# All projections first, then attention core, output product and adapters in one loop

**Profiler page.** How to read it: one execution, slowest core, us unless ns; L and a number is a source line. 1 busy time by engine, 2 the same in 40 slices (tenths; PEclk the granted TensorE clock), 3 DMA queues, 4 the chain that set the end, 5 groups by cost and what they waited for, 6 DMA issues and landing times. The chain is left out here.

```text
span 1451.2 us, 20581 instructions
## 1 busy us (share of the span) xinstructions
PE 1245.5 (86%) x6331; PEld 876.9 (60%) x6331; DVE 856.0 (59%) x1771; ACT 569.8 (39%) x1720; POOL 542.8 (37%) x557
## 2 busy tenths in 40 slices
PE   1278739999999999999986999999848996499998
PEld 1136636666666666666653878878623453388887
DVE  7979966656655565556654343343386856744442
ACT  3366543566666566655666211111113223000000
POOL 5506635333333333333335221221177743222221
PEclk8668769999999999999997999999959998699999
DMA  4037843200000000000034110010040000011111
GB/s 98 30 106 233 264 146 94 81 1 0 0 0 0 0 0 0 0 0 0 0 76 86 30 43 29 29 43 29 14 160 0 1 1 0 15 44 43 43 43 58
DMA packets 81015, 66.80 MB, mean 46 GB/s; under 512 B 25418, under 2 KB 69580, under 8 KB 80852
## 3 DMA queue, kind: packets, MB, share of 16 engines
q1 hardware_dynamic: 80980, 66.38, 15.1%
HBM read 45.39 MB, written 20.97 MB: 46 GB/s over the span
## 5 line engine op out<-in xcount | busy, mean ns | idle before, releaser
L616 POOL TENSOR_TENSOR pr<-pr,rsum 128x512 f32<-128x512 f32 x128 | 140.5, 1098 | 286.5 <-DVE rsum L705 286.5
L783 PE MATMUL ps<-whi,xhi 128*128 128x512 f32 x384 | 204.7, 533 | 2.0 <-DVE xlo L686 2.0
L888 ACT ACTIVATE pr<-ps,mx 128x128 f32<-128x128 f32 x512 | 180.7, 366 | 62.3 <-DVE mx L701 62.2
L697 DVE TENSOR_TENSOR ps<-ps,mask 128x512 f32<-128x512 f32 x128 | 89.4, 699 | 122.0 <-PE ps L794 121.7
L785 PE MATMUL ps<-whi,xlo 128*128 128x512 f32 x384 | 151.5, 395 | 0.0
L784 PE MATMUL ps<-wlo,xhi 128*128 128x512 f32 x384 | 151.5, 394 | 0.0
L794 PE MATMUL ps<-kT,qT 128*128 128x512 f32 x256 | 135.0, 619 | 3.9 <-ACT pr L888 2.4
L895 ACT ACTIVATE pT<-ps 128x512 f32<-128x512 f32 x128 | 76.7, 599 | 111.6 <-PE ps L800 111.6
L1121 PE MATMUL ps<-wohi,ohi 128*128 128x512 f32 x256 | 110.9, 433 | 8.8 <-DVE wolo L995 8.8
L1003 POOL TENSOR_TENSOR olo<-H,ohi 128x512 fp32r<-128x512 f32 x32 | 41.0, 1284 | 178.3 <-ACT ohi L1178 178.3
L888 ACT ACTIVATION_READ_ACCUMULATOR pr<-ps,mx 128x1 f32 x512 | 104.6, 204 | 0.0
(11 more groups left out here) (296 smaller groups left out, 2568.0 us busy)
## 6 DMA issues: line engine op xcount, KB each, us to landing
s4d_out<-X SPq DMA_DIRECT2D x16, 512.0 KB, 3.2
H<-s4d_out SPq DMA_DIRECT2D x16, 512.0 KB, 4.0
h<-s4d_out SPq DMA_DIRECT2D x16, 512.0 KB, 3.9
out<-work SPq DMA_DIRECT2D x16, 512.0 KB, 2.6
basis<-in_basis SPq DMA_DIRECT2D x8, 512.0 KB, 3.3
wb<-in_L_ffn_W_base SPq DMA_DIRECT2D x16, 256.0 KB
weff_out<-wst SPq DMA_DIRECT2D x16, 256.0 KB, 2.6
H<-in_L_attn_Wq SPq DMA_DIRECT2D x8, 512.0 KB, 4.2
```

Of the source, the lines that this page charges most:

```text
L616: G.tensor_tensor(tile, tile, rsum[:, g % 2, :].unsqueeze(2).to_broadcast([P, 4, T]), ALU.mult).then_inc(s_pn, 1)
L783: M(out, xhi[:, k, :], whi[:, k, n], start=(k == 0), stop=False)
L888: last = A(pr[:, g % 2, j, :], ps[:, B_S + g % 2, j * T:(j + 1) * T], ACT.Exp, bias=mx[:, g % 2, j:j + 1], scale=SCALE, accum_out=rsum[:, ...
```

**Timings so far.**

| | before |
|---|---|
| median of 3 runs | 1465.87 us (1454.05 to 1466.48) |
| the profiled execution: its time, its span | 1452.94 us, 1451.2 us |
| mean granted TensorE clock (share of full speed) | 0.927 |
| PE busy | 1245.5 us (86%) |
| DVE busy | 856.0 us (59%) |
| ACT busy | 569.8 us (39%) |
| POOL busy | 542.8 us (37%) |
| DMA | 66.80 MB, mean 46 GB/s |
| normalise a sample for the projections, first and last start | 205.3 and 703.0 us |
| normalise a sample for the adapters, first and last start | 808.1 and 1039.8 us |

**Reference program.**

```python
h = s4d_kernel(log_dt, x, B, inv_A_real, A_imag, 1024)        # (16, 128, 1024)
n = layernorm(h)
q = rope(n @ Wq)                # 32 heads of 32
k = rope(n @ Wk); v = n @ Wv    # 8 heads of 32; 4 query heads share one
att = causal(q @ k.T / sqrt(32))
h = h + (softmax(att) @ v) @ Wo
n = layernorm(h)
logits = n @ route_w.T          # 8 experts, the best one is taken
wh = one_hot(argmax(logits)) * max(logits) * (n @ A.T)    # rank 16
h = h + wh @ Bw
# second block: weights and delays of the autocorrelation's top 6
corr = irfft(abs(rfft(layernorm(h)))**2)
w, delay = top_k(corr, 6)
h = h + sum(roll(layernorm(h), delay) * softmax(w))
h = h + layernorm(h) @ (W_base + decoded update).T + bias
```

**Modification.**

`attention_phase` and `lora_phase` become `project_phase` and `core_phase`. `project_phase` takes 16 tiles of 8 time steps by 16 samples, loads each from DRAM (`s4d_out` is now laid out time first), projects it, rotates Q and K and stores Q, K and V to a new DRAM tensor; `Wo` is split within it. `core_phase` loads Q, K, V by sample and runs 18 steps: step i holds the attention core of sample i, the output product of sample i-1 and the adapters of sample i-2. The mask is subtracted and the scores are negated through `k`, so the maximum becomes a minimum and one small scaling falls away. `s4d_out` is written in pieces of 512 bytes and read in rows of 4 KB; before it was the other way round. In `shift_phase` the counting of lags and weights moves into the branch for the general case, which isn't taken for these inputs.

```diff
...
-                        dst = s4d_out[:, :, bass.ds((i * 2 + par) * HC, HC), :].rearrange("c a t b -> (c a) (t b)")
-                        sp.dma_start(dst, ST[:, par, :]).then_inc(d_st[par], 16)
+                        dst = s4d_out[bass.ds((i * 2 + par) * HC, HC), :, :].rearrange("t c (a b) -> (c a) t b", b=LB)
+                        sp.dma_start(dst, ST[:, par, :].rearrange("p (t b) -> p t b", b=LB)).then_inc(d_st[par], 16)
...
-def attention_phase(nc, d, cst, s4d_out, HO, wraw, d_w, whi, load_wo):
...
+def project_phase(nc, d, cst, s4d_out, qkv_out, x, xn, xhi, xlo, wraw, d_w, wlo, wohi, woraw, wolo, load_wo, d_wo):
...
+                def load(i):
+                    sp.dma_start(x[:, :], s4d_out[bass.ds(i * TL, TL), :, :].rearrange("t c l -> (t c) l")).then_inc(d_x, 16)
+                def store(i, m):
+                    sp.wait_ge(s_qk, i * 3 + m + 1)
+                    if m == 0:
+                        sp.wait_ge(s_v, i + 1)
+                    sp.dma_start(qkv_out[bass.ds(i * TL, TL), :, m * 512:(m + 1) * 512].rearrange("t c n -> (t c) n"), qkv[:, m * 512:(m + 1) * 512]).then_inc(d_st[m], 16)
...
+                def body(i, more):
+                    if more:
+                        sp.wait_ge(s_xn, i + 1)
+                        load(i + 1)
+                    for m in range(3):
+                        store(i, m)
+                load_wo(sp)
+                body(0, True)
+                with sp.Fori(1, NT - 1) as i:
+                    body(i, True)
+                body(NT - 1, False)
...
+                def rope(i, m):
+                    pool.wait_ge(s_rp, i * 3 + m + 1)
+                    out, b = rotated(m), by_head(rp[:, m % 2, 0:512 if m else KVD], m)
+                    G.tensor_tensor(out, out, b, ALU.add).then_inc(s_qk, 1)
...
+                def stats(i):
+                    dve.wait_ge(d_x, (i + 1) * 16)
+                    V.bn_stats(st[:, 0, :], x[:, 0:512])
+                    V.bn_stats(st[:, 1, :], x[:, 512:1024]).then_inc(s_ln, 1)
+                    dve.wait_ge(s_ln, i + 1)
+                    V.tensor_copy(nop[:, 0:1], eps[:, :])
+                    V.bn_aggr(mv[:, :], st[:, :, :]).then_inc(s_mv, 1)
+                def normalise(i):
+                    dve.wait_ge(s_rs, i * 2 + 2)
+                    wait(dve, s_tx, i, 2, 0)
+                    V.tensor_scalar(xn[:, :], x[:, :], mv[:, 0:1], rs[:, 0:1], ALU.subtract, ALU.mult).then_inc(s_xn, 1)
...
+                def low_wo(k):
+                    dve.wait_ge(s_wohi, k + 1)
+                    V.tensor_tensor(wolo[:, bass.ds(k, 1), :], woraw[:, bass.ds(k, 1), :], wohi[:, bass.ds(k, 1), :].bitcast(F32), ALU.subtract)
+                def body(i, ahead, weights):
+                    if ahead:
+                        stats(i + 1)
+                        normalise(i + 1)
+                    rope(i, 0)
+                    if weights:
+                        low_wo(i - WO_AT)
+                    rope(i, 1)
+                    if ahead:
+                        low_x(i + 1, 0)
+                        low_x(i + 1, 1)
+                    rope(i, 2)
...
+                def project(i, m, split):
+                    out, n = ps[:, B_Q + m, :], slice(m * 512, m * 512 + 512)
+                    wait(pe, s_rp, i, 3, m - 2)
+                    for k in range(KC):
+                        if m == 0 and k % 4 == 0:
+                            pe.wait_ge(s_xlo, i * 2 + k // 4 + 1)
+                        if split and k in (0, 5):
+                            pe.wait_ge(s_wlo[k // 5], m + 1)
+                        M(out, xhi[:, k, :], whi[:, k, n], start=(k == 0), stop=False)
+                        M(out, xhi[:, k, :], wlo[:, k, n], start=False, stop=False)
+                        last = M(out, xlo[:, k, :], whi[:, k, n], start=False, stop=(k == KC - 1))
+                        if m == 2 and k == 3:
+                            last.then_inc(s_free, 1)
+                    last.then_inc(s_qkv, 1)
+                def body(i, ahead, split):
+                    project(i, 0, split)
+                    project(i, 1, split)
+                    if ahead:
+                        transpose_x(i + 1)
+                    project(i, 2, split)
...
+                def evict_x(i):
+                    for half in range(2):
+                        if half:
+                            wait(act, s_qkv, i, 3, 0)
+                        else:
+                            wait(act, s_free, i, 1, 0)
+                        act.wait_ge(s_tx, i * 2 + half + 1)
+                        A(xhi[:, 4 * half:4 * half + 4, :].rearrange("p k t -> p (k t)"), ps[:, B_R + half, :], ACT.Copy).then_inc(s_txe, 1)
...
+def core_phase(nc, d, cst, s4d_out, qkv_out, HO, adapt, up, wohi, wolo):
...
+        AT = [0, 3, 5, 7, 8, 10, 13, 14, 16]
...
+                def body(z):
+                    i = z.i
+                    if z.ahead:
+                        sp.wait_ge(s_tk, 2 * i + 2)
+                        load_qk(i + 1, 1)
+                    if z.wo:
+                        wait(sp, s_res, i, 2, -2)
+                        load_h(i - 1)
+                    if z.core:
+                        wait(sp, s_pv, i, NG, 0)
+                        load_v(i, 1)
+                    if z.ahead2:
+                        sp.wait_ge(s_tk, 2 * i + 3)
+                        load_qk(i + 2, 0)
+                    if z.ahead:
+                        sp.wait_ge(s_pv, NG * i + 4)
+                        load_v(i + 1, 0)
...
+                def maxima(i, g):
+                    dve.wait_ge(s_sc, i * NG + g + 1)
+                    tile = ps[:, B_S + g % 2, :].rearrange("p (h k) -> p h k", k=T)
+                    V.tensor_tensor(tile, tile, mask[:, :].unsqueeze(1).to_broadcast([P, 4, T]), ALU.subtract).then_inc(s_msk, 1)
+                    dve.wait_ge(s_msk, i * NG + g + 1)
+                    V.tensor_reduce(mx[:, g % 2, :], tile, AX.X, ALU.min).then_inc(s_mx, 1)
...
+                def body(z):
+                    i = z.i
+                    for s in range(NG):
+                        if z.core:
+                            maxima(i, s)
+                        if z.has(s, 1):
+                            sums(i, s)
+                        if s == 0 and z.lora:
+                            residual(i - 2, 1)
+                            stats(i)
+                        if s == 1 and z.lora:
+                            normalise(i)
+                        if s == 3 and z.wo:
+                            low_output(i - 1, 1)
+                        if s == 4 and z.lora:
+                            choose(i)
+                        if s == 6 and z.wo:
+                            residual(i - 1, 0)
+                        if s == 7 and z.core:
+                            low_output(i, 0)
+                        if s == 7 and z.lora:
+                            finish(i)
...
+                def scores(i, g):
+                    if g % 4 == 0:
+                        pe.wait_ge(s_qe, 2 * i + g // 4 + 1)
+                        pe.wait_ge(s_ke, 2 * i + g // 4 + 1)
+                    wait(pe, s_exp, i, NG, g - 1)
+                    M(ps[:, B_S + g % 2, :], qT[:, g // 4, g % 4, :], kT[:, g // 4, :, :].rearrange("p j t -> p (j t)"), start=True, stop=True).then_inc(s_sc, 1)
+                def probsT(i, s):
+                    n = i * NG + s - 2
+                    pe.wait_ge(s_pn, n + 1)
+                    wait(pe, s_pte, i, NG, s - 2)
+                    for j in range(4):
+                        last = nc.tensor.transpose(ps[:, B_PT, j * T:(j + 1) * T], pr[:, s % 2, j, :], ident[:, :])
+                    last.then_inc(s_pt, 1)
...
+                def body(z):
+                    i = z.i
+                    for s in range(NG):
+                        units = list(range(AT[s], AT[s + 1])) if z.wo else []
+                        if z.core:
+                            scores(i, s)
+                        output(i, units[:1])
+                        if z.has(s, 2):
+                            probsT(i, s)
+                        output(i, units[1:2])
+                        late = (s - 3) % 4 == 0
+                        if z.has(s, 3) and not late:
+                            values(i, s)
+                        output(i, units[2:])
+                        if z.has(s, 3) and late:
+                            values(i, s)
+                        if z.first and s >= 4:
+                            adapters(s)
+                        if s == 0 and z.core:
+                            wait(pe, s_out, i, 2, -4)
+                            transpose_q(i, 1, 0)
+                            transpose_k(i, 1, 1)
+                        if s == 2 and z.lora:
+                            transpose_xn(i, z.core)
+                        if s == 3 and z.lora:
+                            routes(i)
+                        if s == 4 and z.ahead:
```

(155 more changed lines are left out.)

683 lines of the change are left out of this document (246 added, 437 removed).

**Outcome.** The kernel now needs 1.9% more time.

The changed kernel takes 1489.83 us in the median of four runs (1486.66 to 1492.44), the kernel before 1462.66 us in four (1454.05 to 1466.48). The ratio is 1.0193, 95% interval 1.0137 to 1.0249: 27 us slower. The profiled executions lie 39.4 us apart (spans of 1490.6 and 1451.2 us): that of the kernel before took 1452.94 us, less than any of its four runs, that of the changed kernel 1492.44 us, the longest of its four.

What follows compares the result with a forecast made beforehand. TensorE was taken as the limit. Attention and adapters would end at 1036 us against 1055 (19 us saved), the weight choice save 7 us and input-tile waits cost 9 us: net about -17 us, placed at 1446 us, range 1424 to 1474.

Steps and rivals of the forecast that it cites:

- None of the matmuls goes away, and what can go is between the loops: Attention and adapter loops: TensorE's matmuls cost the same; savings come from the lone core drain and Wo split between loops.
- the 19 us that were forecast to be saved there: Attention and adapters: the new order ends at 1036 us against 1055 us, before the input-tile cost.
- Projection tile of 17.5 us: New projection loop: 72 slots of 0.23 us and eight transposes, about 17.5 us a tile.
- 0.6 us a tile: Projections: cost of the single input tile, its load issued behind a store awaiting the last rotation; 9 us in all.
- 14 full steps of 32 us: Core loop: 14 full steps at 32 us a sample, running from 563 to 1011 us.
- First core step of 22 us: Start of the core loop: a first step with nothing beside it, 22 us.
- Closing steps of 25 us: End of the core loop: two closing steps, 25 us together, from 1011 to 1036 us.
- Handover of 11 us: Between projections and core loop, through DRAM: last rotation, store, load and first transposes, about 11 us.
- Weight choice, 7 us: Weight choice: DVE runs alone in the last 12 us, of which about 7 us go.
- the thin steps: Core loop's ends: first step 22 us, thinner second step 28 us, two closing steps 25 us together.
- its strongest rival: Fused loop stalls TensorE 2.5 us a step, input tile 1.5 us a tile: about 1490 us; slower by over 1%, chance 0.17.

Runs made afterwards that it cites:

- all edits: Changed kernel with early input-tile load, early subtraction from the values' bank, paired adapter transposes, and Wo's load behind the second tile's: 1428.14 us, ratio 0.9793 to the kernel before.

**Why the prediction was wrong.**

It said 1446 us, range 1424 to 1474, faster by over 1% the likeliest; it came out at 1489.8 us, 27 us (1.9%) slower than before. The main cause is two waits of TensorE that repeat with every tile and sample: for the normalised input tile of the projections, whose load was issued behind a store, and for the one PSUM bank of the attention values, which VectorE emptied too late. They sit in the stretch from the first normalisation to the start of the correlation, which took 889.3 us for 848.6 before. With the orders of these two changed and nothing else, it took 845.0 us, 44.3 us less, and the whole kernel 1438.9 us, 50.9 us less than as it was. One alone gave 22.8 us, the other alone 27.2 us in the whole time, and 20.5 and 22.8 us in that stretch.

Point by point:

- **None of the matmuls goes away, and what can go is between the loops: right, but worth little as it stood.** 6331 matmul records in both. Of the 19 us that were forecast to be saved there, 3.6 us were seen once the two waits were gone, and 16.4 us (832.2 for 848.6 us) once the first core step's adapters and the order of the load of Wo were mended too.
- **Projection tile of 17.5 us: right as the cost of the work.** With the load ahead of the store the tiles came 17.27 us apart.
- **"0.6 us a tile" for the load behind the store: the chain was named rightly and mis-sized.** The interval was 18.8 us, so it cost 1.5 us a tile; with the load of the next tile issued ahead of the third store and nothing else, the kernel took 1467.1 us, 22.8 us less. The forecast's sum reached 511 us for the last projection (9 us of waits in it), the trace 517.6. The sum missed by less than the 0.9 us a tile that were missing (13 us over 15 tiles), in part because the work of a tile is 17.27 us and had been put at 17.5.
- **"14 full steps of 32 us": wrong, 467.1 us instead of 448. This is the step that failed by most.** 32 us was taken as what the old loops leave over (34 + 15.5 - 17.5), so that their few waits were assumed for the new loop too. In the new loop the values' bank has two readers in a row, ScalarE and then VectorE, and VectorE's program order put masking, minimum and reciprocal in between. TensorE waited 1.09 and 0.40 us a step. With the subtraction put first and nothing else, a step took 31.5 instead of 33.5 us and the kernel 1462.7 us.
- **First core step of 22 us: wrong, 32.6 us.** It holds 24 transposes of the adapters' weights and 16 evictions (copies out of PSUM by ScalarE), which "nothing beside it" left out. The evictions alternate two banks, and TensorE waited for ScalarE in the middle of the last four groups of heads, 4.5 us in all, with its mean granted clock at 0.81. With two evictions' worth in each bank and nothing else changed, the step took 25.5 us at a clock of 0.94; the whole kernel took 5.1 us less, which its four runs don't set apart from noise.
- **Closing steps of 25 us: wrong, 37.1 us.** In the last of them TensorE waits for VectorE or ScalarE before each of its four pieces (4.21, 0.69, 1.81 and 0.37 us), and its mean granted clock over the 37.1 us is 0.78, in the last 15.1 us 0.50 (1.2 GHz). No run isolates that.
- **Handover of 11 us: right.** Last projection at 517.6 us, first scores at 528.9. So the round trip through DRAM costs 11.3 us once, of which 8.1 us is the wait for the first K tile, and no wait of TensorE for a load of Q, K or V shows in the full steps.
- **Weight choice, 7 us: right in kind, a little low.** The stage became 10.2 us shorter; put alone into the kernel before, it gave 8 us (1449.9 against 1458.2 us).
- **Not forecast: the correlation.** The same code took 179.3 us instead of 170.9 us in the profiled executions. With nothing but the subtraction out of the values' bank put first it took 170.8 us, with nothing but the load put first 179.5 us; what decides is open.

The sum of the forecast closes on the trace: 1036 + 9 = 1045 us was forecast for the end of the adapters. To that come 6.6 (projections), 0.3 (handover), 10.6 (first step), 1.3 (second), 19.1 (full steps) and 12.1 (close), which is 1095, the measured start of the correlation. So of the 50 us that were missing 25.7 us lie where the two waits are, and 24.0 us in the thin steps, two at the start and two at the end of the core loop, which the forecast had also costed too low. Two small slips are in its adding up: 17 us off the 1465.87 us that it had for the kernel before is 1449 us and not 1446, and 1446 us with 50 us on top is 1496 us and not 1490.

The forecast had named this outcome as its strongest rival, about 1490 us by 2.5 us a step and 1.5 us a tile, and held it for unlikely. Its two places were the right ones: measured by what the edits removed it was 2.0 us a step and 1.5 us a tile. That the total came out at 1490 us is partly luck, since the thin steps and the correlation added what the steps fell short of. The chance of 0.17 for it was too low: a loop made of three pipelines on four engines in fixed program order had been costed from TensorE's work alone, and the orders of VectorE and SP that make both waits stand in the diff.

**What to carry to other kernels.**

When loops are fused or recut, go through each shared buffer once more: who is its last reader, what stands ahead of that read in its engine's program order, and does a wait for something younger come first? Here two changes of order, at no cost in work, took 50.9 us off and turned a loss of 27 us into a gain of 19, of which the unrelated weight choice is about half or more (8 us when put alone into the kernel before, 10.2 us in its stage). When a change has several parts, measure each alone before crediting the main one. Put a load into a queue as soon as its buffer is free, not behind a store that waits for the end of the same tile. And a wait of 1 us in a loop is seen in the share of the busiest engine within that loop (443 of 467 us), not in the page's total.

**What the runs showed of the hardware.**

The untouched correlation took 170.8 to 171.1 us in four of the profiled kernels (the kernel before, and the three in which VectorE frees the values' bank early: that alone, with the early load, with all edits), 173.9 us in the kernel before with the new weight choice, and 179.3 to 179.6 us in three (changed, load moved alone, adapters alone). One place of the difference is the stretch from 108 to 117 us after the start of the correlation. It is shown for the kernel before and then for the changed kernel; columns are stretch, length, PE busy, granted clock, DMA share, GB/s:

```profile
1161.90:1170.90 9.00, 9.00 (x32) 1.00 0.00 0
```

```profile
1203.00:1212.00 9.00, 9.00 (x13) 0.50 0.00 0
```

At the granted clock of 1.00 (2.4 GHz) 32 matmul records fit into it, at 0.50 (1.2 GHz) 13, and PE is counted busy throughout in both. In the 9 us ahead of it TensorE was busy 6.92 us in the kernel before and 6.93 us in the changed kernel, at a mean clock of 0.81 and 0.91. So after much the same work and idle time the clock was at full speed in the one and at half in the other, and it stayed at half over 9 us in which PE was counted busy throughout. The two had parted earlier in the same code: over the 49 us ahead of that the clock was 1.00 before (44.7 us busy) and 0.90 in the changed kernel (45.4 us busy). What decides is open; no run isolated it. So about 8 us between two single executions of these kernels may be this and not an edit. The 2.0 us a step of the early subtraction don't hang on it: they are read inside the core loop, where the changed kernel's clock is 1.00 too.
